# Scaling the rows of ten of sixteen groups on ScalarE, with roots from logarithm and exponential, in a state-space mixer with routed experts

### What does this kernel compute?

```python
def _layernorm(x, axis=-1, eps=1e-05):
    m = jnp.mean(x, axis=axis, keepdims=True)
    v = jnp.var(x, axis=axis, keepdims=True)
    return (x - m) / jnp.sqrt(v + eps)

# x: (32, 256, 128) float32, 8192 tokens of 128 channels
xn = _layernorm(x, axis=-1)
x = x + _L0_attn_ref(xn, ...) + _L0_ffn_ref(xn, w_gate, w1, w3, w2)

# _L0_ffn_ref: 8 experts, the best 2 for each token
logits = xt @ w_gate
top_logits, sel = jax.lax.top_k(logits, TOP_K)
probs = jax.nn.softmax(top_logits, axis=-1).astype(x.dtype)
h = jax.nn.silu(jnp.einsum('td,edh->eth', xt, w1)) * jnp.einsum('td,edh->eth', xt, w3)
y = jnp.einsum('eth,ehd->etd', h, w2)
...
# _L0_attn_ref: projection, convolution of 4 taps, gates, a linear recurrence
# along the 256 steps of each sequence, output projection
```

### What was edited?

Groups 0 to 3, 14 and 15 are still scaled by VectorE, and groups 4 to 13 by ScalarE, with `Identity`, a scale and a bias for each row. For this VectorE makes rstd and shift = -mean * rstd. The root is exp(-0.5 * ln(var)) in place of a square root and a reciprocal, so that one table of ScalarE's serves the front. VectorE's front is split into spread, variance, factors and scale, each quarter has its own small buffers, and the pieces stand in a new order. The second chunk's ranks stand at group 11 in TensorE's stream, not at group 7. GpSimd also waits for the rows of both scaling engines before each chunk.

```diff
+ROWS_V = (0, 1, 2, 3, 14, 15)
+ROWS_A = tuple(g for g in range(GROUPS) if g not in ROWS_V)
+RANKS_AT = (3, 11, 15)
+ROOTS_AT = {6: 2, 8: 3}
...
             for n, (q0, qn) in enumerate(CHUNKS):
                 gp.wait_ge(s_slot, n + 1)
+                gp.wait_ge(s_xn, rows_v(q0 + qn))
+                if rows_a(q0 + qn):
+                    gp.wait_ge(s_xna, rows_a(q0 + qn))
...
-                    if g == (q0 + qn) * QT // GT - 1:
+                    if g == RANKS_AT[n]:
...
-            act.preload_act_table_set("sqrt_and_others")
+            act.preload_act_table_set("natural_log_exp_and_others")
...
-            for q in range(QUARTERS):
...
-                act.activation(std, var, ACT.Sqrt).then_inc(s_std, 1)
-                if 0 < q < QUARTERS - 1:
-                    softmax_exp(q - 1)
-                    act.preload_act_table_set("sqrt_and_others")
...
+            def normalise(g):
+                q = g * GT // QT
+                act.wait_ge(s_shift, q + 1)
+                for t in range(g * GT, (g + 1) * GT):
+                    at = slice(t - q * QT, t - q * QT + 1)
+                    last = act.activation(xn_row[:, t, 0:D], xacc[:, t, :], ACT.Identity,
+                                          bias=shift[:, q, at], scale=rstd[:, q, at])
+                last.then_inc(s_xna, 1)
+
+            def root(q):
                 act.wait_ge(s_var, q + 1)
+                act.activation(lnv[:, q], var[:, q], ACT.Ln).then_inc(s_lnv, 1)
+                act.wait_ge(s_lnv, q + 1)
+                act.activation(rst[:, q], lnv[:, q], ACT.Exp, scale=-0.5).then_inc(s_std, 1)
+
+            def take(g):
+                act.wait_ge(s_xt, g + 1)
+                act.activation(xnT[:, g * GROUP:(g + 1) * GROUP], PA[:, (g % 2) * 512:(g % 2) * 512 + 512],
+                               ACT.Copy).then_inc(s_xnT, 1)
...
+            root(0)
+            for g in range(QT // GT):
+                take(g)
+            root(1)
+            normalise(4)
+            normalise(5)
+            softmax_exp(0)
+            for g in range(4, GROUPS):
+                take(g)
+                if g in ROOTS_AT:
+                    root(ROOTS_AT[g])
+                if g + 2 < GROUPS and g + 2 not in ROWS_V:
+                    normalise(g + 2)
+                if g == 10:
+                    softmax_exp(1)
...
+            def factors(q):
                 ve.wait_ge(s_std, q + 1)
...
+                link(ve.tensor_tensor(nrt, var[:, q], rst[:, q], ALU.mult))
+                link(ve.scalar_tensor_tensor(nrt, nrt, -0.5, rst[:, q], ALU.mult, ALU.mult))
+                link(ve.scalar_tensor_tensor(rstd[:, q], nrt, 1.5, rst[:, q], ALU.add, ALU.mult))
+                ve.scalar_tensor_tensor(shift[:, q], mv[:, q, :, 0], -1.0, rstd[:, q],
+                                        ALU.mult, ALU.mult).then_inc(s_shift, 1)
...
-            statistics(1)
+            spread(1, 0, QT)
+            variance(1)
             take_logits(0)
+            factors(1)
             choose(0)
-            scale(1, 0, 1)
+            spread(2, 0, QT // 2)
             place(0)
-            scale(1, 1)
-            statistics(2)
+            spread(2, QT // 2, QT)
+            variance(2)
+            spread(3, 0, QT // 2)
+            factors(2)
+            spread(3, QT // 2, QT)
+            variance(3)
             take_logits(1)
             choose(1)
-            scale(2)
+            factors(3)
+            for g in ROWS_V[QG:]:
+                scale(g)
             place(1)
-            norm(3)
             take_logits(2)
             take_logits(3)
             choose(2)
             mixer(ve, mix, -1, 0)
             place(2)
```

More of the change, by code:

```diff
@@ L150, in block_kernel @@
         st = flat(gbuf[:, :, :])[:, 0:QT * 6].rearrange("p (j s) -> p j s", s=6)
[L151 to L155, removed]
+        mv = flat(gbuf[:, :, :])[:, 128:256].rearrange("p (q j s) -> p q j s", q=QUARTERS, s=2)
+        var = flat(gbuf[:, :, :])[:, 256:320].rearrange("p (q j) -> p q j", q=QUARTERS)
+        rst = flat(gbuf[:, :, :])[:, 320:384].rearrange("p (q j) -> p q j", q=QUARTERS)
+        lnv = flat(gbuf[:, :, :])[:, 384:448].rearrange("p (q j) -> p q j", q=QUARTERS)
+        nrt = flat(gbuf[:, :, :])[:, 448:448 + QT]
+        rstd = sb("rstd", [P, QUARTERS, QT])
+        shift = sb("shift", [P, QUARTERS, QT])
         def je(t):
@@ L189, in block_kernel @@
         s_var = sem("s_var")
+        s_lnv = sem("s_lnv")
         s_std = sem("s_std")
+        s_shift = sem("s_shift")
         s_xn = sem("s_xn")
+        s_xna = sem("s_xna")
         s_xt = sem("s_xt")
@@ L274, in mixer, with rows_v, rows_a @@
                 whole(g)
+        def rows_v(quarters):
+            return sum(g < quarters * QT // GT for g in ROWS_V)
+        def rows_a(quarters):
+            return sum(g < quarters * QT // GT for g in ROWS_A)
         @block.sync
@@ L513, in _ @@
             for g in range(GROUPS):
-                pe.wait_ge(s_xn, g + 1)
+                if g in ROWS_V:
+                    pe.wait_ge(s_xn, ROWS_V.index(g) + 1)
+                else:
+                    pe.wait_ge(s_xna, ROWS_A.index(g) + 1)
                 if g >= 2:
@@ L633, in softmax_exp @@
                 J = slice(q0 * QT, (q0 + qn) * QT)
-                act.preload_act_table_set("natural_log_exp_and_others")
+                if n == 2:
+                    act.preload_act_table_set("natural_log_exp_and_others")
                 act.wait_ge(s_dlt, n + 1)
                 act.activation(den[:, J], dlt[:, J], ACT.Exp).then_inc(s_edl, 1)
-            for q in range(QUARTERS):
-                act.wait_ge(s_var, q + 1)
-                act.activation(std, var, ACT.Sqrt).then_inc(s_std, 1)
-                if 0 < q < QUARTERS - 1:
-                    softmax_exp(q - 1)
-                    act.preload_act_table_set("sqrt_and_others")
[L644 to L649, removed]
+            def normalise(g):
[6 more added lines that the diff above has]
+                last.then_inc(s_xna, 1)
@@ new lines, in root @@
+            def root(q):
+                act.wait_ge(s_var, q + 1)
+                act.activation(lnv[:, q], var[:, q], ACT.Ln).then_inc(s_lnv, 1)
[5 more added lines that the diff above has]
+                               ACT.Copy).then_inc(s_xnT, 1)
+                if g - 1 in SETUP_AT:
+                    setup(SETUP_AT.index(g - 1))
@@ L767, in _, with spread @@
             ve.sem_inc(s_add, 1)
-            def statistics(q):
-                ve.wait_ge(s_x[q] if q else s_x0, 16)
-                for j in range(QT):
+            def spread(q, j0, j1):
+                if j0 == 0:
+                    ve.wait_ge(s_x[q] if q else s_x0, 16)
+                for j in range(j0, j1):
                     if q == 0 and j == QT // 2:
@@ L775, in statistics, with variance, scale @@
                 link(last)
+            def variance(q):
                 for j in range(QT):
-                    last = ve.bn_aggr(mv[:, j, :], st[:, j, :])
+                    last = ve.bn_aggr(mv[:, q, j, :], st[:, j, :])
                 link(last)
-                ve.tensor_scalar(var, mv[:, :, 1], EPS, None, ALU.add).then_inc(s_var, 1)
+                ve.tensor_scalar(var[:, q], mv[:, q, :, 1], EPS, None, ALU.add).then_inc(s_var, 1)
                 ve.wait_ge(s_var, q + 1)
+            def factors(q):
                 ve.wait_ge(s_std, q + 1)
[L782 to L800, removed]
+                link(ve.tensor_tensor(nrt, var[:, q], rst[:, q], ALU.mult))
[3 more added lines that the diff above has]
+                                        ALU.mult, ALU.mult).then_inc(s_shift, 1)
+            def scale(g):
+                q = g * GT // QT
+                ve.wait_ge(s_shift, q + 1)
+                for t in range(g * GT, (g + 1) * GT):
+                    at = slice(t - q * QT, t - q * QT + 1)
+                    last = ve.tensor_scalar(xn_row[:, t, 0:D], xacc[:, t, :], rstd[:, q, at], shift[:, q, at],
+                                            ALU.mult, ALU.add)
+                last.then_inc(s_xn, 1)
             def pick(logit, best, oh, t_, c_, shape):
@@ L973, in mix_before_experts @@
                 softplus(g)
-            norm(0)
+            QG = QT // GT
+            spread(0, 0, QT)
+            variance(0)
+            factors(0)
+            for g in range(QG):
+                scale(g)
             ve.wait_ge(s_cst, 13)
```

### What did one profiled run look like?

How to read it: one execution, slowest core, us unless ns; L and a number is a source line. 1 busy time by engine, 2 the same in 40 slices (tenths; PEclk the granted TensorE clock), 3 DMA queues, 4 the chain that set the end, 5 groups by cost and what they waited for, 6 DMA issues and landing times.

```text
span 678.4 us, 8344 instructions
## 1 busy us (share of the span) xinstructions
PE 486.6 (72%) x2118; PEld 336.9 (50%) x2118; DVE 446.2 (66%) x945; ACT 311.1 (46%) x380; POOL 318.1 (47%) x317
## 2 busy tenths in 40 slices
PE   2472333487888888887698679769786977888772
PEld 2471322333434444436586567658665765444342
DVE  6844340297999999997655345546453543599975
ACT  1220110167888888885233223233232321588770
POOL 1077377217888660000656556655656545632100
PEclk9999965587899999999989789899997988989985
DMA  9111011003411112002435344444545432199911
GB/s 258 47 54 56 21 57 53 20 11 114 108 42 40 36 37 79 0 0 82 147 107 149 104 137 124 127 135 128 145 121 144 129 110 63 19 186 227 240 41 31
DMA packets 72565, 63.25 MB, mean 93 GB/s; under 512 B 9386, under 2 KB 64846, under 8 KB 72544
## 3 DMA queue, kind: packets, MB, share of 16 engines
q1 hardware_dynamic: 61152, 37.50, 20.5%
q0 software_dynamic: 11392, 25.53, 14.2%
HBM read 39.50 MB, written 25.31 MB: 96 GB/s over the span
## 4 chain that ended last, share of the span: by engine, by line
DVE 33%; issue 22%; PE 20%; another core or an unknown queue 11%; SPq 10%; ACT 2%; DMA 2%; DVEq 0%; ACTq 0%
DVE acc L920 6%; PE PD L575 5%; SPq L300 4%; DVE hbuf L884 3%; DVE ybuf L896 3%; DVE ybuf L890 3%; DVE ebuf L907 2%; DVE gbuf L870 2%; PE PB L479 2%; PE PC L447 2%; PE PA L561 2%; DVE xacc L932 1%; PE PA L565 1%; DVE al L873 1%
## 5 line engine op out<-in xcount | busy, mean ns | idle before, releaser
L392 POOL DMA_INDIRECT moe_out<-xn,dst_u x156 | 159.0, 1019 | 177.9 <-DVE xn L1093 131.9
L384 POOL DMA_INDIRECT moe_in<-xn,slot_u x128 | 142.9, 1117 | 105.3 <-DVE slot_u L854 64.4
L1052 DVE TENSOR_TENSOR xn<-xn,PB 128x1024 f32<-128x1024 f32 x39 | 47.5, 1218 | 60.3 <-remote 36.0
L575 PE MATMUL PD<-xn 128*128 128x128 f32 x624 | 76.6, 276 | 2.3 <-DVE xn L1093 1.4
L920 DVE SCALAR_TENSOR_TENSOR acc<-PA,cw,acc 128x510 f32<-128x510 f32 (+2 forms) x96 | 68.8, 736 | 9.9 <-issue 7.9
L575 PEld LDWEIGHTS PD<-xn 128*128 128x128 f32 x624 | 73.0, 192 | 3.9 <-issue 3.5
L726 ACT ACTIVATE xn<-PA 128x1024 f32<-128x1024 f32 x39 | 39.8, 1022 | 56.9 <-PE PA L565 40.3
L561 PE MATMUL PA<-xhi,whi 128*128 128x512 f32 x78 | 36.9, 473 | 39.2 <-issue 33.0
L490 PE MATMUL PC<-xc,Wc 128*128 128x512 f32 x128 | 60.7, 619 | 0.0
L468 PE MATMUL PA<-xnT,WinT 128*128 (+1 forms) x64 | 38.1, 725 | 28.5 <-DVE acc L920 23.9
L447 PE MATMUL PC<-wg,xnT 128*128 128x8 f32 x128 | 26.2, 337 | 44.6 <-ACT xnT L646 30.4
(11 more groups left out here) (145 smaller groups left out, 949.3 us busy)
## 6 DMA issues: line engine op xcount, KB each, us to landing
xn<-in_L_ffn_w_dram SPq DMA_DIRECT2D x117, 128.0 KB
xn<-moe_in SPq DMA_DIRECT2D x39, 266.0 KB
xacc<-moe_out POOLq DMA_DIRECT2D x16, 512.0 KB, 7.6
out_dram<-xacc SPq DMA_DIRECT2D x8, 512.0 KB, 6.3
moe_out<-xn,dst_u POOLq DMA_INDIRECT x156
moe_in<-zrow SPq DMA_DIRECT2D x8, 266.0 KB
moe_in<-xn,slot_u POOLq DMA_INDIRECT x128
xacc<-in_L_attn_x_dram SPq DMA_DIRECT2D x2, 512.0 KB, 4.5
```

What stands on the lines that cost most here:

```text
L384: gp.indirect_dma_start(xs_dram, bass.IndirectOffsetOnAxis(ap=slot_u[:, k, j:j + 1], axis=0), xn_row[:, j, :], None).then_inc(s_scat, 16)
L392: gp.indirect_dma_start(yt_dram, bass.IndirectOffsetOnAxis(ap=dst_u[:, t, j:j + 1], axis=0), yo[t % OUTS][:, j, :], None, bounds_check=PAI ...
L575: last = pe.matmul(PD[:, 512 + j * D:512 + (j + 1) * D], hid[b][:, k * SLOTS + j * P:k * SLOTS + (j + 1) * P], w2b[b][:, k * D:(k + 1) * D ...
L1052: ve.tensor_tensor(hid[b], sil, PB[:, :], ALU.mult).then_inc(s_hid, 1)
```

### How long did it take before?

| | |
|---|---|
| median of 3 runs | 688.28 us |
| the profiled execution: its time, its span | 680.26 us, 678.4 us |
| busy share: TensorE, VectorE, ScalarE, GpSimd | 72%, 66%, 46%, 47% |
| mean granted TensorE clock | 0.905 |
| POOL L384, the scatter: instructions, busy | 128, 142.9 us |
| DMA over the span | 63.25 MB, 93 GB/s |

### What did the forecast say?

The prediction took the front to be bounded by holds of instruction streams while the scatter runs; the end moves with the last logits, about 20 us earlier: 688 - 20 = 668 us, range 638 to 694.

### What happened to the run time?

Slower: a run takes 6.4% more time than it did.

The changed kernel takes 730.51 us (median of 10 runs, 726.19 to 735.61) and the kernel before 686.73 us (10 runs, 684.43 to 690.8): a ratio of 1.0641, interval 1.0599 to 1.0683. It is 44 us slower.

The account below looks back on a forecast made before the run.

Parts of the forecast that it names:

- the front is bounded by holds under the scatter, and not by arithmetic: Up to about 153 us no engine is full; instruction streams are held while the scatter runs, ScalarE idle 57.8 us.
- the last logits come some 20 us earlier: Front: last logits, taken at 131.89 us before, move the end by what they move, expected about 20 us.
- The 86 us taken for a front without any hold: Front: without any hold the last logits could come some 45 us earlier, at about 86 us.
- 10.7 us leave VectorE, most of it inside the holds: Front: 40 scalings leave VectorE, 16 taking 4.26 us, so 10.7 us go, most of it inside the holds.
- the second chunk would follow the first without GpSimd's gap: Front: GpSimd's gap between issues at 72.54 and 83.33 us goes; with holds as now, only these 10.8 us are won.
- After the last logits the same 21 us of choosing and placing follow, and then unchanged work: Behind the front: 21 us and later work stay the same, so the end moves by what the last logits move.
- the holds fall on streams that fetch new instructions: Slower side: holds hit streams fetching new instructions, and ScalarE's is now longer; slower by over 1% had chance 0.17.
- The worst case built on this, one more hold and 697 us: ScalarE's longer stream: one more hold of 19 us less the 10 us saved ends at 697 us.

### Why was the prediction wrong?

The prediction said 668 us, 638 to 694, and faster with a chance of 0.67. The kernel took 730.51 us.

**The main cause.** GpSimd issues the scatter's indirect DMAs back to back, one each 1.27 us, and in stretches of this train the other engines get TensorE's results late, by up to 53 us, and stand for up to 20 us at a time. SyncE, which waits for none of these results, is slowed too: eight issues of its fill take 58.80 us, and 8.39 us with the scatter moved away. The kernel before paid 58.6 us for this up to the end of the mixer's first stage, nearly all in its front; the changed kernel pays 106.1 us, since its third chunk follows the second at once, 96 scatters from 90.59 to 219 us without the 24.7 us pause that there was, and they lie on the mixer's first steps. (Each of these times is from one profiled execution.) With the scatter moved behind the stage the two kernels reach its end at 244.16 and 246.10 us, against 350.23 and 304.69 us as they are. With a memset of 0.22 us, and a wait for it, behind each scatter, one comes each 1.47 us where VectorE does not slow it, and the changed kernel takes 640.32 us, 7.7% less than the kernel before. That gain is the pause's and not the change's: by the 1.9 us between the two stage ends, the kernel before would by estimate gain nearly as much, but it was not run so.

**That the front is bounded by holds under the scatter, and not by arithmetic: right.** Without the scatter the old front takes its last logits at 75.5 us, not at 131.89 us.

**That the last logits come some 20 us earlier: right in direction, too small.** They came 39.4 us earlier, at 92.47 us. The 86 us taken for a front without any hold was too late as well: with the scatter moved away they come at 70.07 us.

**That 10.7 us leave VectorE, most of it inside the holds: the first half right, the second in keeping with the runs.** VectorE is busy 11.5 us less. Without holds the change is worth 5.4 us at the last logits and 1.9 us at the end of the stage.

**That the second chunk would follow the first without GpSimd's gap: wrong.** Its ranks now stand at group 11 in TensorE's stream. The gap between the last issue of the first chunk and the first of the second grew from 10.8 to 17.2 us (73.40 to 90.59 us). The gap that went is the one between the second and the third chunk.

**"After the last logits the same 21 us of choosing and placing follow, and then unchanged work": the step that failed.** The instructions are unchanged and their time is not. The 21 us behind the last logits already became 30.8 us (92.47 to 123.22 us), all of the excess in VectorE's short instructions behind the slots, 14.4 us where they took 5.3. From the third chunk's slots to the end of the stage the kernel before took 156.7 us (148.0 to 304.69) and the changed one 241.6 us (108.60 to 350.23). The sum moved the end by what the front moved, and left out that a scatter issued earlier meets other work: it charged the holds to the front, where it had seen them, and not to the scatter. In the trace before, the third chunk, from 148.47 us on, left the mixer's steps alone but for one wait of 1.4 us. I read it as a sign that only newly loaded code is held.

**That the holds fall on streams that fetch new instructions: wrong.** No instruction packet moved from 112 to 222 us in the changed kernel while ScalarE was held six times, and the same code ran without such waits as soon as the scatter was moved or paced. The worst case built on this, one more hold and 697 us, had the right side and a fifth of the size (9 of 44 us).

**Why the mixer was spared before and not after.** In the kernel before, the third chunk began beside a busy VectorE, and 46 scatters took the 71 us from 148 to 219 us, one each 1.5 us. In the changed kernel 54 went out in the 74 us from 145 us on, one each 1.4 us with a pause of 3 us among them, as VectorE, held itself, was busy for 15.64 us of these. Held back until the steady steps, the same 96 scatters brought no hold. The Trainium skill, SBUF — State Buffer, section "SBUF: two separate sides", says that VectorE and GpSimd take a pair of ports in turn and that the loser waits for the whole instruction; the rows agree as far as one scatter's 0.97 us grows to 2.48 us beside VectorE's work. That a held VectorE leaves GpSimd at full rate and so keeps the holds alive fits these numbers, but no run shows the loop by itself. A slower rate does not end a hold at once: seven scatters from 149.59 to 160.99 us came one each 1.9 us, and ScalarE's wait that began at 150.45 us still lasted until 167.75 us.

**What stays open** is which part of the chip is full. The DMA engines do not look it: their busy share was 0.23 in the worst stretch. Nor is the rate of 1.27 us enough by itself: with the whole scatter moved behind the stage, the kernel before issued its 128 at that rate with some 250 semaphore updates recorded in each 20 us, while in the changed kernel they fell to 27 to 30, the number that also stands in its held stretches. Updates are missing from the record there. Of the 2048 increments with which the 128 scatters report, 16 each, and for which the experts wait, the trace of the changed kernel holds 266, that of the kernel before 821, and with the scatter moved 499 and 2048; with the short memset behind each scatter it holds 1581. That may be why the profile names no releaser for these waits. The runs do not tell a late write of PSUM from late news of it, and since every time here is of an execution whose clock was recorded, they do not tell either whether the recording itself slows the engines; SyncE's register instructions start in steps of 0.70 us or multiples of it in the held stretch, about the spacing of the recorded updates, which would fit such a limit as well as one of the chip's own. A run without recording was not made. The Trainium skill, NOTIFIC — the notification-queue block, section "Overflow: three behaviours, one of which stalls the engine", says that this block's internal pipeline holds its producers back rather than lose a record. No run here shows that it did, and records are missing from these traces all the same; where they were lost, no run shows either.

### What carries over to other kernels?

A wait whose releaser the profile cannot name can belong to what else runs at that moment, and not to the code that waits. Before work is moved earlier, ask which of those neighbours moves with it and what it will meet next, and move the neighbour out of the way in a run of its own: here that showed a change worth 1.9 us at the end of the stage, between holds of 59 and 106 us.

Where a long train of indirect DMAs from GpSimd runs beside engines that pass each other results, pacing it is worth a run. A memset of 0.22 us and a wait for it behind each of 128 scatters took some 90 us off this kernel (730.51 to 640.32 us, measured at different times). Whether it does so in an execution that is not recorded, no run shows.

### What did the runs show of the hardware that was not expected?

- Beside indirect DMAs issued one each 1.27 us, results of TensorE were read up to 53 us after their modelled ends; with a pause behind each, one each 1.47 us at the least, there was no such wait, in the same kernel with the same DMAs.
- SyncE's eight fills took 58.80 us in the held stretch, 19.51 us in the kernel before and 8.39 us with the scatter moved away.
- The holds are not there from the first scatter on. The second train of the changed kernel, of 96, began at 90.59 us, and VectorE took its last logits, chose and wrote the slots until 108.79 us without one; the first of some 20 us ended at 134.16 us.
- Where the engines were held, the trace itself had gaps: 28 to 30 semaphore updates in each 20 us, from 120 to 220 us of the changed kernel.
- In held stretches even VectorE's short linked instructions wait for each other: between 114 and 123 us operations of 0.2 to 0.3 us had gaps of up to 1.2 us between them.
